# Layer 1 as one section, worked by halves, with its end rebuilt

## The edit

The three sections of layer 1 become one function, stage_layer1, with one section. The first norm's result is taken over by halves: shift, first mixture and the first low-rank products follow for each half. The low-rank products of the gate get a name of their own (logate) and come after the first mixing products; the gate's mixing products (mg) come ahead of the value projections (pv). In the recurrence ScalarE writes the first columns, VectorE multiplies both banks in one instruction, and ScalarE and GpSimd make the gate (ScalarE tanh, a copy and an addition of one, GpSimd the product). The matrices that gather the outputs contain the subtraction of the head's mean, the bonus term is added by the same accumulation through the matrix centre, and ScalarE squares the sums straight from PSUM. VectorE makes the last product of states and r. The output's rows of both halves are written ahead of the second norm's normalisation, and channel mixing goes by halves, in tiles used before.

```diff
-        BANKS = {'low': (0, 1, 2, 3), 'mw': (4, 5, 6, 7), 'mk': (0, 1, 2, 3), 'd1': (4, 5), 'mv': (6, 7, 0, 1), 'mr': (2, 3, 4, 5),
-                 'pk': (6, 7, 0, 1), 'd2': (2, 3, 4, 5), 'pv': (6, 7, 4, 5), 'mg': (6, 7, 4, 5), 'pr': (6, 7, 4, 5), 'pg': (6, 7, 4, 5)}
-        uses = [(what, n, 'dve' if what[0] == 'm' or what == 'pg' else 'act') for what in BANKS for n in range(len(BANKS[what]))]
+        BANKS = {'low': (0, 1), 'mw': (4, 5, 6, 7), 'mk': (0, 1, 2, 3), 'logate': (4, 5), 'd1': (6, 7), 'mv': (4, 5, 0, 1), 'mr': (2, 3, 6, 7),
+                 'pk': (4, 5, 0, 1), 'd2': (2, 3, 6, 7), 'mg': (0, 1, 4, 5), 'pv': (6, 7, 2, 3), 'pr': (4, 5, 6, 7), 'pg': (4, 5, 6, 7)}
+        uses = [(what, n, 'dve' if what[0] == 'm' else 'act') for what in BANKS for n in range(len(BANKS[what]))]
...
+            for h in range(2):
+                dve.wait_ge(ln.turned_out, 2 * h + 2)
+                for c in range(NC):
+                    dve.tensor_tensor(sx2[:, c, two(h), :], xe[:, c, two(h), 0:S], xe[:, c, two(h), 1:R1], ALU.subtract).then_inc(cm_shifted, 1)
+                mix(xk, 'L1_xattn_ffn_maa_k', h)
+                mix(xr, 'L1_xattn_ffn_maa_r', h)
+                if h:
+                    for c in range(NC):
+                        square(c, 0)
...
+        def channel_mix_tensor(pe):
+            for h in range(2):
+
+                pe.wait_ge(cm_mixed, 4 * h + 2)
+                for c in range(NC):
+                    n = 2 * c + h
+                    for k in range(NC):
+                        mm = pe.matmul(ps[:, n, :], w['ffn_Wk'][:, k, c * P:(c + 1) * P], flat(xk[:, k, two(h), :]), start=k == 0, stop=k == NC - 1)
+                    mm.then_inc(k_full, 1)
+                pe.wait_ge(cm_mixed, 4 * h + 4)
+                pe.wait_ge(ln.turned_out, 4)
...
+                        if c == 0:
+                            pe.wait_ge(dve_free, nth(num['mg', 1]))
+                        else:
+                            pe.wait_ge(act_free, nth(num['pv', 3]))
...
+                    if what in ('low', 'logate'):
+                        pe.wait_ge(first_ok, NC * n + NC)
                         src = lambda c: flat(first[:, c, bh(n), :])
-                        product(key, m['maa_w1'], slice(0, P) if n < 2 else slice(P, NMIX * KM), src, P if n < 2 else KM)
+                        if what == 'low':
+                            product(key, m['maa_w1'], slice(0, P), src)
+                        else:
+                            product(key, m['maa_w1'], slice(P, NMIX * KM), src, KM)
...
+                def gather_bonus(n):
+                    if n == 0:
+                        pe.wait_ge(centre_ok, 1)
+                    pe.wait_ge(ru_v, n // 2 + 1)
+                    pe.matmul(ps[:, 4 + n, :], centre[:, :], att[:, n // 2, half(n)], start=False, stop=False)
+
+                for e in range(2, S1):
+                    spread_values(e, 0)
+                    if e == S1 - 1:
+                        gather_outputs(e - LATE, range(NC))
+                    spread_values(e, 1)
                     if e == 2:
                         pe.wait_ge(ruk_ok, NC)
-                        pe.wait_ge(dve_free, nth(num['pg', 3]))
+                        pe.wait_ge(act_free, nth(num['pg', 3]))
                         for n in range(4):
                             pe.matmul(ps[:, 4 + n, :], same[:, :], flat(ruk[:, n // 2, bh(n), :]), start=True, stop=True).then_inc(ru_full, 1)
-                    g = e - LATE
-                    if g == 0:
                         pe.wait_ge(gather_ok, S1)
 
                         pe.wait_ge(ru_read, 4)
-                    pe.wait_ge(z_ok, NC * g + NC)
-                    for n in SEQ:
-                        mm = pe.matmul(ps[:, 4 + n, :], gather[:, g, :], z[g % 2][:, n // 2, half(n)], start=g == 0, stop=g == S1 - 1)
-                        if g == S1 - 1:
-                            mm.then_inc(g_full, 1)
-                    if g < S1 - 1:
-                        mm.then_inc(g_full, 1)
-                for i, n in enumerate(SEQ):
-
-                    pe.wait_ge(att_ok, i + 1)
-                    pe.matmul(ps[:, n, :], same[:, :], att[:, n // 2, half(n)], start=True, stop=True).then_inc(mean_full, 1)
-                for i, n in enumerate(SEQ):
-                    pe.wait_ge(sq_ok, i + 1)
-                    pe.matmul(ps[:, 4 + n, :], same[:, :], sq[:, n // 2, half(n)], start=True, stop=True).then_inc(var_full, 1)
+                    if e < S1 - 1:
+                        gather_outputs(e - LATE, range(NC))
+                    if e >= 5:
+                        gather_bonus(e - 5)
...
+                gather_bonus(3)
+                gather_outputs(S1 - 2, range(NC))
+                gather_outputs(S1 - 1, range(NC))
+                for n in range(4):
+                    pe.wait_ge(sq_ok, n + 1)
+                    pe.matmul(ps[:, n, :], same[:, :], sq[:, n // 2, half(n)], start=True, stop=True).then_inc(var_full, 1)
...
+                for h in range(2):
+                    for c in range(NC):
+                        dve.wait_ge(ln1.turned_out, NC * h + c + 1)
+                        dve.tensor_tensor(sx[:, c, two(h), :], xe[:, c, two(h), 0:S], xe[:, c, two(h), 1:R1], ALU.subtract).then_inc(shifted, 1)
+                    for c in range(NC):
+                        dve.wait_ge(shifted, NC * h + c + 2)
+                        dve.scalar_tensor_tensor(first[:, c, two(h), :], sx[:, c, two(h), :], chip.vec('L1_xattn_maa_x', c), xe[:, c, two(h), 1:R1], ALU.mult, ALU.add).then_inc(first_ok, 1)
...
+                dve.scalar_tensor_tensor(centre[:, :], same[:, :], -1.0 / S1, chip.ident[:, :], ALU.mult, ALU.add).then_inc(centre_ok, 1)
                 for e in range(S1):
-                    dve.tensor_copy(gather[:, e, e:P:S1], same[:, e:P:S1]).then_inc(gather_ok, 1)
+                    dve.tensor_scalar(gather[:, e, :], same[:, :], -1.0 / S1, None, ALU.mult).then_inc(gather_low, 1)
+                for e in range(S1):
+                    dve.wait_ge(gather_low, e + 1)
+                    dve.tensor_scalar(gather[:, e, e:P:S1], same[:, e:P:S1], 1.0 - 1.0 / S1, None, ALU.mult).then_inc(gather_ok, 1)
...
+                for c in range(NC):
+                    values_low(c)
                 for e in range(S1):
                     for c in range(NC):
-                        for n in (2 * c, 2 * c + 1):
-                            dve.wait_ge(v_full, 4 * e + n + 1)
-                            dve.tensor_tensor(batches(ps[:, n, :]), kT[:, c, bh(n), 0:S], batches(ps[:, n, :]), ALU.mult).then_inc(kv_ok, 1)
-                        dve.wait_ge(kv_ok, 4 * e + 2 * c + 2)
-                        dve.tensor_copy(batches(kv_of(c))[:, :, 0:1], m['s0'][:, c, :, e:e + 1]).then_inc(s0_ok, 1)
                         dve.wait_ge(s0_ok, e * NC + c + 1)
+                        later = batches(kv_of(c))[:, :, 1:S]
+                        dve.tensor_tensor(later, kT[:, c, :, 1:S], later, ALU.mult).then_inc(kv_ok, 1)
+                        dve.wait_ge(kv_ok, e * NC + c + 1)
                         if e >= 2:
                             dve.wait_ge(z_ok, (e - 2) * NC + c + 1)
                         dve.tensor_tensor_scan(flat(state[:, e % 2, c, :, :]), flat(wT[:, c, :, :]), kv_of(c), 0.0, ALU.mult, ALU.add).then_inc(st_ok, 1)
-                    if e == 1:
-                        for n in range(4):
-
-                            c, h = ch(n)
-                            dve.wait_ge(th_ok, n + 1)
-                            dve.scalar_tensor_tensor(gT[:, c, half(n)], tanh_of(n), 1.0, ps[:, bank_of(('pg', n)), :], ALU.add, ALU.mult).then_inc(dve_free, 1)
-
-                def centre(i):
+                        if (e, c) == LAST:
+
+                            dve.wait_ge(g_full, S1 - 2)
+                            dve.wait_ge(st_ok, S1 * NC)
+                            dve.wait_ge(z_ok, S1 * NC - 1)
+                            dve.tensor_tensor(z[e % 2][:, c, :], rT[:, c, :], flat(state[:, e % 2, c, :, :]), ALU.mult).then_inc(z_ok, 1)
...
+                    if q % 2:
+                        ln.statistics(dve, q // 2)
+                for h in range(2):
+                    ln.normalise(dve, h)
+                channel_mix_vector(dve)
...
+                    if e in (2, 5):
+                        for n in (0, 1) if e == 2 else (2, 3):
+                            pool.wait_ge(th_more, n + 1)
+                            pool.wait_ge(act_free, nth(num['pg', n]))
+                            pool.tensor_tensor(gT[:, n // 2, half(n)], tanh_of(n), gT[:, n // 2, half(n)], ALU.mult).then_inc(gate_ok, 1)
...
+                def first_states(e, c):
+
+                    act.wait_ge(v_full, 4 * e + 2 * c + 2)
+                    act.activation(batches(kv_of(c))[:, :, 0:1], m['s0'][:, c, :, e:e + 1], ACT.Copy).then_inc(s0_ok, 1)
...
+                    if what == 'pr' and n == 0:
+                        first_states(0, 0)
```

(104 more changed lines are left out.)

165 lines of the change are left out of this document (45 added, 120 removed).

## The program it belongs to

```python
xn = _ln(x, ln1_w, ln1_b)
sx = _token_shift(xn, state[:, i1])             # previous token minus this one
xxx = jnp.tanh((xn + sx * maa_x) @ maa_w1).reshape(b, l, 5, 1, 32)
xxx = jnp.matmul(xxx, maa_w2).reshape(b, l, 5, E)
x5 = xn[:, :, None] + sx[:, :, None] * (maa_stack + xxx)
w = jnp.exp(-jnp.exp(time_decay + jnp.tanh(x5[:, :, 1] @ decay_w1) @ decay_w2))
r, k, v = x5[:, :, 3] @ Wr.T, x5[:, :, 0] @ Wk.T, x5[:, :, 2] @ Wv.T
g = jax.nn.silu(x5[:, :, 4] @ Wg.T)

def step(s, rkvw):                              # a scan over the tokens
    r_t, k_t, v_t, w_t = rkvw
    a = k_t[:, :, :, None] * v_t[:, :, None, :]
    out = jnp.einsum('bhk,bhkd->bhd', r_t, u * a + s)
    return (a + w_t[:, :, :, None] * s, out)

m = jnp.mean(a4, axis=-1, keepdims=True)        # per head, 8 features
var = jnp.mean((a4 - m) ** 2, axis=-1, keepdims=True)
att = ((a4 - m) * jax.lax.rsqrt(var + EPS)).reshape(b, l, E) * gn_w + gn_b
x = x + att * g @ Wo.T
xn2 = _ln(x, ln2_w, ln2_b)
sx2 = _token_shift(xn2, state[:, i0])
xk, xr = xn2 + sx2 * ffn_maa_k, xn2 + sx2 * ffn_maa_r
x = x + jax.nn.sigmoid(xr @ ffn_Wr.T) * (jnp.square(jax.nn.relu(xk @ ffn_Wk.T)) @ ffn_Wv.T)
```

## Where the time went without the edit

| | before |
|---|---|
| time, median of 3 (range) | 1258.51 us (1257.48 to 1259.13) |
| profiled execution, its own time | 1257.39 us |
| its span in the profile | 1255.7 us |
| granted TensorE clock, mean | 0.981 |
| busy over the span: PE, DVE, ACT, POOL | 91%, 65%, 51%, 54% |

### Profiler output for the unedited kernel

The page is one execution under the profiler, slowest core; times in us unless marked ns, Lnnn a source line. Parts: engine busy times, 40 slices in busy tenths (PEclk is TensorE's granted clock), DMA queues, the critical chain, the costliest instruction groups (busy, mean ns, idle before and its releaser), DMA issues. The chain is left out here.

```text
span 1255.7 us, 20660 instructions
## 1 busy us (share of the span) xinstructions
PE 1142.1 (91%) x7388; PEld 889.8 (71%) x7388; DVE 822.2 (65%) x2013; ACT 642.1 (51%) x1428; POOL 683.9 (54%) x742
## 2 busy tenths in 40 slices
PE   5999999999999999999998967987578999999996
PEld 4788888887978788888887852443355676667674
DVE  6776666676656766667666545598557655666774
ACT  3655654566545555565566111510325655777764
POOL 3656664666645656556575312386005655566874
PEclk9999999999999999999999988999889999999999
DMA  6210220121102210221020200000001100000000
GB/s 213 67 44 26 68 67 16 53 68 62 56 18 67 68 44 25 68 68 51 18 68 17 84 17 0 1 1 0 1 0 61 35 2 1 2 1 2 10 10 18
DMA packets 35111, 47.06 MB, mean 37 GB/s; under 512 B 3865, under 2 KB 22082, under 8 KB 35010
## 3 DMA queue, kind: packets, MB, share of 16 engines
q1 hardware_dynamic: 34640, 44.83, 11.3%
q10 hardware_dynamic: 370, 0.91, 0.2%
HBM read 44.69 MB, written 1.05 MB: 36 GB/s over the span
## 5 line engine op out<-in xcount | busy, mean ns | idle before, releaser
L444 POOL TENSOR_TENSOR a_prob<-a_prob,a_inv_total 128x512 f32<-128x512 f32 x128 | 144.2, 1126 | 208.2 <-DVE a_inv_total L732 208.2
L1967 POOL TENSOR_TENSOR scores<-scores,neg_max 128x512 f32<-128x512 f32 x144 | 147.5, 1040 | 77.4 <-DVE neg_max L1835 77.2
L637 ACT ACTIVATE a_prob<-psum,a_neg_max 128x257 f32<-128x257 f32 x256 | 119.0, 472 | 94.3 <-DVE a_neg_max L729 93.4
L1758 ACT ACTIVATE prob_T<-psum 128x512 f32<-128x512 f32 x192 | 113.1, 600 | 35.5 <-PE psum L1679 34.1
L1679 PE MATMUL psum<-ident,scores 128*128 128x128 f32 x768 | 117.8, 279 | 1.5 <-POOL scores L1967 1.5
L1679 PEld LDWEIGHTS psum<-ident,scores 128*128 128x128 f32 x768 | 85.7, 141 | 36.8 <-issue 16.3
L736 DVE TENSOR_TENSOR a_probT_lo<-psum,a_probT_hi 128x512 fp32r<-128x512 f32 x128 | 88.0, 687 | 32.5 <-ACT a_probT_hi L641 32.0
L1835 DVE CUSTOM_DVE_ANT_0 scores<-psum,ctx_rows 128x256 f32<-128x256 f32 x256 | 93.5, 420 | 18.7 <-PE psum L1666 9.3
L566 PE MATMUL psum<-ident,a_prob 128*128 128x128 f32 x512 | 77.8, 274 | 24.0 <-DVE a_probT_lo L736 21.7
L566 PEld LDWEIGHTS psum<-ident,a_prob 128*128 128x128 f32 x512 | 60.0, 140 | 44.5 <-issue 20.9
L641 ACT ACTIVATE a_probT_hi<-psum 128x512 fp32r<-128x512 f32 x128 | 76.7, 599 | 22.2 <-PE psum L566 22.2
(11 more groups left out here) (347 smaller groups left out, 3340.7 us busy)
## 6 DMA issues: line engine op xcount, KB each, us to landing
wk_raw<-in_L_xattn_wk SPq DMA_DIRECT2D x16, 512.0 KB, 6.3
wq_raw<-in_L_xattn_wq SPq DMA_DIRECT2D x16, 512.0 KB, 5.6
wv_raw<-in_L_xattn_wv SPq DMA_DIRECT2D x16, 512.0 KB, 3.7
wo_raw<-in_L_xattn_wo SPq DMA_DIRECT2D x16, 512.0 KB, 3.9
ctx_rows<-in_ctx SPq DMA_DIRECT2D x3, 512.0 KB, 4.1
x_rows<-in_x SPq DMA_DIRECT2D x2, 512.0 KB, 9.7
ctx_rows<-in_mask_Bx1xSxS_ff SPq DMA_DIRECT2D x1, 1024.0 KB, 5.5
out_dram<-x_rows SPq DMA_DIRECT2D x4, 256.0 KB, 2.1
```

The lines of the kernel that those rows point to most:

```text
L444: pool.tensor_tensor(prob[:, m % 4, :, 0:S], prob[:, m % 4, :, 0:S], rtot[:, m % 4, :].unsqueeze(2).to_broadcast([P, 2, S]), ALU.mult)
L637: act.activation(prob[:, m % 4, q, 0:S + 1], s_bank(g)[:, q, 0:S + 1], ACT.Exp, bias=negm[:, m % 4, q:q + 1], accum_out=tot[:, m % 4, q:q ...
L1758: act.activation(pT[:, i % PT, :], t_bank(i), ACT.Exp, scale=1.0 if on_scalar(i) else -1.0).then_inc(exp_ok, 1)
L1967: pool.tensor_tensor(sc[:, i % SC, :, :], sc[:, i % SC, :, :], m[:, i % SC, :].unsqueeze(2).to_broadcast([P, 2, S]), ALU.subtract).then_in ...
```

## Forecast, written ahead of the run

Layer 1 was taken as a chain of short dependent stages with one engine working at a time. Savings of 9 + 7 + 6 = 22 us off 1258.51 gave 1236.5 us, range 1230 to 1245.

## Measured

New time over old: 0.984, so faster.

The changed kernel took 1237.44 us (median of 4 runs, 1237.12 to 1239.6), against 1257.99 us for the kernel before: a ratio of 0.984, with a 95% interval of 0.9823 to 0.9857. The profiled execution took 1237.52 us, its span is 1235.8 us, and the granted clock is 0.983 as a mean.

What follows compares the result with a forecast made beforehand.

Steps and rivals of the forecast that it cites:

- Front: Layer 1's shift, first mixture and low-rank products: halves, no section boundary and two products moved later save 9 us.
- Recurrence: The 16 steps of layer 1, VectorE nearly full: savings there are outweighed by later values and ScalarE's columns, 1 us worse.
- The saving: VectorE in each of 16 steps: one multiplication and no first-column copy save about 0.24 us, 4 us over all.
- The loss: In the 16 steps: values one mixing product later and ScalarE's first columns behind three activations leave the stage 1 us worse.
- The end: Last gather to first head normalisation: addition, mean product and centring go, VectorE takes GpSimd's last product; 7 to 8 us saved.
- TensorE has spare time for the centred bonus: In the 16 steps: TensorE can add the centred bonus in its spare time; no size of its own given.
- Second norm and channel mixing: Layer 1's last part: earlier normalisations, no section boundary, first product waiting for half the shift and mixture; 6 us saved.
- both normalisations end about 1.6 us earlier: In layer 1's second norm: both normalisations finish about 1.6 us sooner, part of a 6 us saving.
- The forecast way to end slower: Each of 16 steps waits 1.6 us for ScalarE's column: 26 us back, 1262 us; chance of slower 0.02.

## Afterwards

### Why the prediction came out right, and where single steps were off

The main cause of the 20.55 us (1257.99 to 1237.44) is that layer 1 is a chain of short stages, and work or a whole-tile wait was taken out of it at four places, whose gains add up. Undone one at a time from the changed kernel, they lengthen layer 1 by 5.2 us (first norm as its own section, shift and mixture as whole tiles), 3.2 us (the gate's low-rank products ahead of the mixing), 7.2 us (mean, centring, bonus addition and last product as before) and 5.9 us (channel mixing as its own section, in whole tiles): 21.5 us. Against that stands one loss, 1.8 us, where the gate's mixing comes ahead of the values. That leaves 19.7 us, and 19.7 us lie between the lengths of layer 1 before and after (203.86 and 184.19 us). That it comes out to the tenth is luck: each length is from one execution, and up to 1.8 us of a difference are a stretch of lower clock that fell elsewhere. The columns on VectorE again (1.9 us more) and the values ahead of the gate's mixing (3.3 us less) have such a part in them, 1.7 and 1.5 us.

Below, a lead is by how much earlier than before the changed kernel gets to an event, counted in both from the start of layer 0's last addition.

- Front, forecast 9 us (6 by halves and without the section boundary, 3 by two of the four low-rank products moved behind the first mixing). The first mixing product leads by 9.7 us, the first low-rank product by 6.0. The two parts undone cost 5.2 and 3.2 us. The forecast missed a side gain: with TensorE's wait for GpSimd filled, the decay products took 3.62 and not 5.08 us, and the lead rose to 11.1 us at the key projections.
- Recurrence, forecast 1 us worse in all; from the first mixing product to the last scan the lead fell from 9.7 to 7.9 us, so it was 1.7 us worse. That the number is near is luck, since both of its terms were wrong. The saving: "one multiplication and no copy save about 0.24 us, 4 us over 16 steps". A step that waits for nothing did get 0.26 us shorter, but from first to last scan it took 60.94 us before and 60.86 after: steps that wait got longer, since the column of first states, which ScalarE now writes, needs both banks of the values and arrives behind them. With the columns back on VectorE this stretch took 60.98 us, so the saving is 0.1 us, not 4. The gate's four operations, which had taken VectorE 2.4 us between two scans (824.37 to 826.74), are gone in both; no run put them back alone. The loss: the forecast had the values, one mixing product late, and ScalarE's columns eat that saving and 1 us more. Instead the lead fell from 11.1 us at the key projections to 8.1 at the first spread values, and the clock is all of that: the same 24 products took 13.76 us, 10.69 before, as 0.55 was granted in 784.5 to 792.0 us. The order itself costs later: TensorE waits 2.12 us for the lower parts of the values and the second step starts 1.8 us late. With that order undone the kernel took 1235.24 us.
- The end, forecast 7 to 8 us. From the last scan to the first normalisation of the heads it took 20.27 us before and 13.51 after, 6.8 us. Undone, 3.1 us come back before the end of the last gather, 1.8 of them by a lower clock in it, and 4.1 behind it. "TensorE has spare time for the centred bonus" held: undoing it left the last scan where it was (122.84 and 122.81 us after layer 0's last addition).
- Second norm and channel mixing, forecast 6 us. From the first output product to layer 2 it took 49.40 us before and 44.43 after: 5.0 us. That both normalisations end about 1.6 us earlier was the step that fell short: they end 15.60 us after the first output product before and 14.97 after, 0.6 us. The output products themselves took 9.59 us and not 8.85, as a clock of 0.74 was granted in their 9.7 us and 0.80 in the 9 us before; that is 0.7 us of it. The first product of channel mixing, by boundary and halves, is the rest: with channel mixing put back as its own section it came 4.5 us later.
- The forecast way to end slower, a wait of 1.6 us for ScalarE in each of 16 steps, did not come: six steps waited, 8.6 us in all, where three had waited 2.6 us before.

Sum: 22 us forecast, 19.9 us between the spans of the two profiled executions. The end and channel mixing came out about 1 us lower each and the recurrence 0.7 us lower, the front 0.7 us higher. What was not tried: boundary and whole tiles singly, and the four parts of the end singly.

Of the 6.44 us that are left between the end of the last gather and the first normalisation of the heads, ScalarE's two table loads take 2.56: one ahead of the logarithms (870.03 us), one between them and the exponentials (873.86 us). The Trainium skill, page "ScalarE: Activation LUTs", section "What ACT_TABLE_LOAD costs", gives about 1283 ns for a load, and the trace agrees (1.28 us); with the drain that the page adds, a switch would take 2.66 us, but here the logarithms start 1.31 us after the last square ended (870.02 to 871.33), so the measurement decides. The same page of the Trainium skill, section "Table sets: the hidden batching unit", has one load serve a logarithm and an exponential; this trace shows a second load between them, and again the trace decides.

### What to carry to other kernels

Where a stage is a chain of short dependent steps, read the price of each link from the rows and add the links: the sum came to 22 us here and 19.9 were measured, and the gains of separate stages did not eat each other. A saving on the busiest engine counts only in steps that start when that engine is free; before a helper engine gets a link of the chain, look at the steps that wait, for there its latency is added. When an order is changed to free one engine, check what the next group of the other engine waits for: here that wait was worth 1.8 us. And before a loss of 1 to 3 us is put down to an order, look at the granted clock of the stretch: 3.07 us of the lead went that way here, and 1.7 of the 1.9 us that putting the columns back seemed to cost.

### What the runs showed of the hardware

The granted clock of TensorE fell in stretches in which the engine was busy throughout: 0.55 in 784.5 to 792.0 us of the changed kernel, after 14.19 of 14.20 us and 5.00 of 5.00 us busy at 1.00. Neither of its two levels (1.2 and 2.4 GHz) gives 0.55, so part of the stretch was at half speed: eight mixing products took 5.25 us in place of 3.69. Such a stretch moved when other code moved. Before the change it lay at 805.0 to 808.6 us (0.56), after 21.0 us busy at 1.00 (784.0 to 805.0), where VectorE set the pace and nothing was lost; with the gate's low-rank products put back it lay at 793 to 800 us (0.76). A second kind stands behind a wait: the decay products took 5.08 us before, after a wait of 4.10 us, and 5.22 with the low-rank products put back, after 4.05 us; with the wait filled they took 3.62. The Trainium skill, page "TensorE: Matmul & The Clock Gate", section "What's actually happening", names the same two levels and lets the recent activity of the engine decide between them. The two levels and the falls after a wait of 4 us fit that; the fall at 784.5 us, without a wait ahead of it in the rows, does not show such a cause. It is open.
